# GpSimd makes the first normalisation's power ahead of three blocks of the adjacency's low parts

## The diff under test

In GpSimd's turn the power of the first normalisation (`find_first_deviation`) moves in front of the low parts of adjacency blocks 1 and 2, and block 2 moves behind the power of the second normalisation's second pair, beside block 3. No operation is added, removed or resized, and no semaphore count changes.

```diff
             def turn(m):
                 split = exists(m) and exists(m + 2)
-                if split:
-                    split_adj(m + 2, (1, 2))
                 if exists(m + 1):
                     find_first_deviation(m + 1)
+                if split:
+                    split_adj(m + 2, (1,))
                 if exists(m - 1) and not is_last(m - 1):
                     find_deviation(m - 1, 1)
                 if split:
-                    split_adj(m + 2, (3,))
+                    split_adj(m + 2, (2, 3))
                 if exists(m + 1):
                     add_bias(m + 1)
```

## The program it belongs to

```python
# x (16, 512, 256), adj (16, 512, 512), all weights 256 x 256
h = relu(einsum('bnm,bmf->bnf', adj, x) @ W0) * mask      # mask: rows of x that are not all zero
x = layernorm(x + h)                                      # the first normalisation
q, k, v = x @ Wq.T + bq, x @ Wk.T + bk, x @ Wv.T + bv
w = adj * exp(einsum('bqd,bkd->bqk', q, k))
w = w / sum(w, axis=2, keepdims=True)
x = layernorm(x + einsum('bqk,bkd->bqd', w, v))           # the second normalisation
```

## The kernel as it stood

| | |
|---|---|
| median of 3 runs | 425.79 us (424.85 to 426.12) |
| the profiled execution's own time | 425.17 us |
| its span | 423.3 us |
| TensorE matmul (PE) busy | 413.6 us, 98% |
| VectorE (DVE) busy | 342.0 us, 81% |
| ScalarE (ACT) busy | 286.8 us, 68% |
| GpSimd (POOL) busy | 207.3 us, 49% |
| chain that ended last, largest shares | PE 40%, POOL 16%, ACT 13%, DMA 13%, DVE 8% |

### Profiler output for the unedited kernel

The page is one execution under the profiler, slowest core; times in us unless marked ns, Lnnn a source line. Parts: engine busy times, 40 slices in busy tenths (PEclk is TensorE's granted clock), DMA queues, the critical chain, the costliest instruction groups (busy, mean ns, idle before and its releaser), DMA issues.

```text
span 423.3 us, 7579 instructions
## 1 busy us (share of the span) xinstructions
PE 413.6 (98%) x2576; PEld 372.0 (88%) x2576; DVE 342.0 (81%) x870; ACT 286.8 (68%) x597; POOL 207.3 (49%) x290
## 2 busy tenths in 40 slices
PE   8999999999999999999999999999999999999994
PEld 6898988989889798988989899898988989898994
DVE  4886869978697796978969698898888888788886
ACT  4685467875668767677776667878576786845582
POOL 3265383643926357383554837364482736531301
PEclk9999999999999999999999999999999999999999
DMA  7910614426163261815416173452517234130102
GB/s 258 326 51 11 189 51 143 156 64 186 50 178 121 76 181 45 227 72 148 153 58 192 51 185 115 134 161 67 187 50 198 103 120 130 51 101 0 51 0 101
DMA packets 32982, 50.17 MB, mean 119 GB/s; under 512 B 2864, under 2 KB 18480, under 8 KB 32944
## 3 DMA queue, kind: packets, MB, share of 16 engines
q1 hardware_dynamic: 32368, 49.17, 37.5%
q10 hardware_dynamic: 576, 0.52, 0.4%
HBM read 33.95 MB, written 15.73 MB: 117 GB/s over the span
## 4 chain that ended last, share of the span: by engine, by line
PE 40%; POOL 16%; ACT 13%; DMA 13%; DVE 8%; issue 5%; SPq 3%; DVEq 0%; POOLq 0%
PE psum L486 10%; PE psum L393 9%; PE psum L417 8%; POOL adj_l L994 8%; DMA x1t_f<-turned 7%; POOL x_l L987 5%; DMA turned<-x1s 5%; PE psum L470 5%; ACT x L624 4%; PE psum L379 4%; ACT x_abs L599 3%; SPq L275 3%; PE psum L347 3%; ACT x1t_h L633 2%; POOL rstd L1015 2%
## 5 line engine op out<-in xcount | busy, mean ns | idle before, releaser
L1033 POOL TENSOR_TENSOR x1b<-x,bv 128x256 f32<-128x256 f32 x64 | 45.1, 735 | 113.7 <-DVE wgt_l L888 111.9
L994 POOL TENSOR_TENSOR adj_l<-adj,adj_h 128x256 fp32r<-128x256 f32 x112 | 79.4, 743 | 0.0
L486 PE MATMUL psum<-v_h,wgt_h 128*128 128x258 f32 x240 | 68.2, 284 | 0.7 <-DVE wgt_l L888 0.6
L486 PE MATMUL psum<-v_l,wgt_h 128*128 128x258 f32 x240 | 67.7, 282 | 0.0
L486 PE MATMUL psum<-v_h,wgt_l 128*128 128x258 f32 x240 | 67.7, 282 | 0.0
L987 POOL TENSOR_TENSOR x_l<-xin,x_h 128x256 fp32r<-128x256 f32 x56 | 39.7, 741 | 38.4 <-ACT x_h L586 36.8
L624 ACT ACTIVATE x<-r,shift,mrstd 128x256 f32<-128x256 f32 x60 | 32.8, 593 | 28.5 <-DVE shift L816 28.5
L633 ACT ACTIVATE x1t_h<-x1t_f 128x512 fp32r<-128x512 f32 x28 | 16.2, 624 | 47.7 <-DMA x1t_f<-turned 47.7
L486 PEld LDWEIGHTS psum<-v_h,wgt_h 128*128 128x128 f32 x240 | 45.5, 190 | 2.2 <-issue 1.6
L417 PE MATMUL psum<-adj_h,x_h 128*128 128x512 f32 x120 | 46.7, 393 | 0.7 <-POOL x_l L1019 0.3
L393 PE MATMUL psum<-x1t_h,y_h 128*128 128x512 f32 x120 | 47.0, 392 | 0.2
(11 more groups left out here) (121 smaller groups left out, 1140.8 us busy)
## 6 DMA issues: line engine op xcount, KB each, us to landing
adj<-in_adj_t SPq DMA_DIRECT2D x64, 256.0 KB, 4.7
xin<-in_x SPq DMA_DIRECT2D x15, 512.0 KB, 3.3
out<-yout SPq DMA_DIRECT2D x15, 512.0 KB, 5.3
turned<-x1s SPq DMA_DIRECT2D x14, 512.0 KB, 2.9
x1t_f<-turned SPq DMA_DIRECT2D x56, 128.0 KB, 3.3
xin<-in_x ACTq DMA_DIRECT2D x4, 128.0 KB, 5.8
wq_f<-in_wq_bq SPq DMA_DIRECT2D x1, 258.0 KB, 5.8
wgt<-in_w SPq DMA_DIRECT2D x1, 256.0 KB, 4.9
```

The source lines that it names most:

```text
L486: last = nc.tensor.matmul(psum[:, q_bank(m)[q], 0:VCOLS], st[:, k, q * P:(q + 1) * P], mv[:, k, :], start=(k == 0 and n == 0), stop=(k == ...
L994: last = nc.gpsimd.tensor_tensor(adj_l[:, k, cols], adj[:, m % RING, k, cols], as32(adj_h[:, k, cols]), ALU.subtract)
L1033: last = nc.gpsimd.tensor_tensor(x1b[:, m % 2, k, :], x1[:, k, :], bv[:, :], ALU.add)
```

## A guess before measuring

The slower of two cycles, GpSimd-VectorE-ScalarE-DRAM (25.60 us) or TensorE (25.04 us), was taken to pace the kernel. Seven early rounds at 0.56 us give 3.9 us: 425.79 - 3.9 = 421.9 us, range 420.4 to 424.9.

## Measured

The kernel now needs 1.2% less time.

With the first power ahead of three blocks the kernel took 420.6 us (median of 5, 420.56 to 421.96), against 426.12 us (424.85 to 432.29) for the kernel before, of which two more executions (428.40 and 432.29 us) were taken since the first three; the ratio is 0.9875, 95% interval 0.9835 to 0.9915. It is faster by about 1.2%. All ratios here leave out executions more than 1.5% above the fastest of the same kernel, such as the one at 432.29 us. The profiled execution took 421.96 us against 425.17, its span is 420.1 us against 423.3.

What follows compares the result with a forecast made beforehand.

Steps and rivals of the forecast that it cites:

- two cycles: GpSimd, VectorE, ScalarE and DRAM transposition at 25.60 us a round beside TensorE at 25.04 us; the slower sets the pace.
- 0.56 us a round: In about seven early rounds, the first cycle's excess over TensorE's pace, predicted as the gain per round.
- only 1.65 us: Ahead of ScalarE's scaling: of 2.80 us moved, about 1.65 us comes through before ScalarE's order and TensorE's value products hold.
- the rest becomes slack: Early rounds: of the 1.65 us shortening, what exceeds the 0.56 us needed to reach TensorE's pace gains no time.
- Seven early rounds at 0.56 us: Early span, 27.82 to 207.02 us: falling to TensorE's pace saves 3.9 us together.
- The pace of the later rounds: TensorE's output products in the later chain recur every 25.04 us; these rounds have next to nothing to give.
- A power that waits for the variance: GpSimd: late variance delays queued adjacency blocks and TensorE's aggregation, 0.3 us in 13 rounds, 429.7 us; slower 0.06.
- Transfers that stretch by what was won: Earlier transposition meets adjacency loads and its transfers stretch, so no change, 425.8 us; within 0.3% 0.17.

## Afterwards

### Why the prediction was right

**What bounded the kernel.** The prediction said that two cycles run side by side, a chain through GpSimd, VectorE, ScalarE and the transposition through DRAM (25.60 us a round) and TensorE (25.04 us), and that the slower one sets the pace. That is the main cause of the measured fall from 426.12 to 420.6 us: with the change TensorE's output products come 24.975 us apart on the average of thirteen rounds on end, none over 25.01 us, and the other engines are gone from the chain that ended last, of which 93% is now TensorE. Putting the power one block later instead gave 447.14 us in its one execution; shortening the cycle at quite another link, by letting ScalarE split x ahead of its absolute sums with GpSimd's order untouched, gave 421.04 us, nearly as good as the change. So it is the cycle's length: about 1.6 us out of another link does the same.

**The cycle's length.** The chain of waits of the kernel before shows it (start, duration, what; us). The x split opens a round, the transfer back from DRAM lies in it:

```profile
54.77 2.84 POOL x_l L987 x4
...
72.17 3.03 DMA x1t_f<-turned
...
79.07 2.84 POOL x_l L987 x4
...
105.74 2.84 POOL x_l L987 x4
...
123.16 4.63 DMA x1t_f<-turned
...
131.66 2.83 POOL x_l L987 x4
```

One round is 79.07 - 54.77 = 24.30 us with a transfer of 3.03, the other 131.66 - 105.74 = 25.92 us with one of 4.63: 21.27 and 21.29 us without. Two more of the six rounds from 54.77 us on have 21.25 and 21.27 us, the other two 21.65. So in that order a transfer of over 3.7 us (3.3 in those two) put a round above TensorE's 24.975 us. TensorE followed: these are the first matmuls of four output products in its timeline of the kernel before (start, duration):

```profile
76.82 0.28 PE L470 MATMUL psum<-w_h,t_h 128*128 128x256 f32 x1
101.80 0.28 PE L470 MATMUL psum<-w_h,t_h 128*128 128x256 f32 x1
127.81 0.28 PE L470 MATMUL psum<-w_h,t_h 128*128 128x256 f32 x1
153.71 0.28 PE L470 MATMUL psum<-w_h,t_h 128*128 128x256 f32 x1
```

After the transfer of 3.03 us TensorE's round takes 24.98 us, after one of 5.02 us 26.01, after that of 4.63 us 25.90. All seven early rounds go this way: behind the three transfers of 3.0 to 3.4 us they take 24.98 to 25.02 us, behind the four of 4.4 to 5.0 us 25.37 to 26.28. The prediction's 0.56 us a round is thus an average of rounds that lose nothing and rounds that lose up to 1.3 us.

With the power behind one block more, one round, from 159.94 to 185.65 us, is 25.71 us with a transfer of 3.07, so 22.64 us without it: about 1.37 us more, which is the added block (5.58 - 4.20 = 1.38 us).

**What comes through.** Two of three blocks, 2.80 us, were taken from in front of the power, and the prediction let only 1.65 us through, since ScalarE's second value copy, and behind it TensorE's value products, would then hold the scaling. That held nearly as said: from one round of the trace before to one of the trace after, ScalarE's idle time ahead of the scaling went from 1.66 to 0.17 us, 1.49 us less. The last 0.17 us are VectorE's, which computes the shift behind a bias (c_key) that had waited 0.77 us for TensorE's value products; VectorE's wait for the first power itself fell from 24.8 to 0.4 us in all. GpSimd got 1.45 us of idle time back ahead of the power in that round, because the variance was not ready.

The prediction also said that 0.56 us a round is all that can be gained and that the rest becomes slack. With one block moved instead of two, two of four executions were already at 420.7 to 420.9 us, but the others took 424.64 and 426.09 us. So the slack is not idle: it covers rounds with slow transfers. One such round lies in the trace of the kernel after (GpSimd's timeline, then the chain of waits):

```profile
127.70 2.84 POOL L987 TENSOR_TENSOR x_l<-xin,x_h 128x256 fp32r<-128x256 f32 x4 [1.54 <-DVE x1t_l L804]
155.21 2.84 POOL L987 TENSOR_TENSOR x_l<-xin,x_h 128x256 fp32r<-128x256 f32 x4 [4.07 <-ACT x_h L586]
177.72 2.83 POOL L987 TENSOR_TENSOR x_l<-xin,x_h 128x256 fp32r<-128x256 f32 x4 [1.58 <-DVE x1t_l L804]
```

```profile
151.49 2.72 PE psum L470 x24
176.50 2.72 PE psum L470 x24
```

ScalarE waited 4.97 us there for the transfer back from DRAM, and the x split came 27.51 us after the one before it, yet TensorE's round took 25.01 us and the next split came 22.51 us later. In the kernel before, a round of 26.67 us of this cycle cost TensorE 1.0 us. That the two slow executions with one block moved had more such rounds is not shown: they were not traced.

**The sum.** Seven early rounds at 0.56 us, 3.9 us, was near: by the starts of TensorE's output products (50.54 to 229.09 us) these seven lost 178.55 - 7 x 24.975 = 3.7 us. What the sum lacked is a loss of 0.4 us in one later round (25.34 us) and a little before the first: in all, the traces show TensorE's same matmuls spread over 362.7 instead of 367.0 us, 4.3 us. The pace of the later rounds, taken as 25.04 us, still held that wait; without it it is 24.975. The medians differ by 5.5 us, 1.2 us more than that, and 420.6 us lies only 0.2 us above the lower end of the predicted range, 420.4 to 424.9. Of the executions that the ratios count, those of the kernel before reach 428.4 us beside the result and 431.32 us beside the experiments, while those of the kernel after end at 421.96. So other executions of the kernel before had more to lose than the profiled one, from which the sum was taken; where they lost it was not traced. That the size fell inside the range is in this part luck.

**The two ways it could have failed.** A power that waits for the variance and delays the low parts queued behind it did come about, 1.45 us in one round of the kernel after, but there the last low part ended at 189.74 us and the aggregation only began at 190.29 us, and TensorE's waits in the kernel after have none for a low part. Transfers that stretch by what was won did not take the gain back: a part of a transfer back from DRAM took 3.4 us to land in the median against 3.3 before, 5.8 at most against 5.0, and ScalarE waited 37.9 us for them in all against 47.7.

### What to carry to other kernels

When a chain of waits runs through many rounds without touching the busiest engine, take the time between two passes of the same operation and hold it against the busiest engine's own round: the difference, not the length of what you remove, is the gain. Look at single rounds too: here the average of 0.56 us hid rounds that lost nothing and rounds that lost 1.3. TensorE at 98% busy can still wait in many rounds; compare the starts of its matmuls with their usual distance. And an off-engine cycle with a transfer in it should be shorter than TensorE's round by more than the transfer's spread, wherever it is cheapest to shorten.

### What the runs showed of the hardware

Low parts of the adjacency that now run while VectorE works took up to 1.25 us, and VectorE's weights products too became slower. The views of the instructions by line of the kernel after (duration min/median/max in ns, first and last start):

```profile
L994 POOL TENSOR_TENSOR adj_l<-adj,adj_h x112: 727/740/1251, 31.7 to 363.5; 128x256 fp32r<-128x256 f32 x112
```

```profile
L914 DVE TENSOR_TENSOR wgt<-wgt,adj x60: 641/686/1310, 38.1 to 391.4; 128x512 f32<-128x512 f32 x60
```

Before, the longest were 768 and 695 ns with nearly the same medians; with ScalarE's x split moved instead, 762 and 694. A weights product was delayed by up to 1310 - 686 = 624 ns, which is less than one of GpSimd's low parts takes (740 ns). In sum GpSimd was busy 6.5 us longer on this line (85.9 against 79.4 us); TensorE did not wait for either. The Trainium skill, page "SBUF — State Buffer", section "SBUF: two separate sides", says that VectorE with two SBUF inputs and GpSimd hold a shared port pair exclusively, for a whole instruction. The trace agrees in that single instructions nearly double (1310 ns) while the median stays at 686 ns; no run here separates the port from other causes. Moving GpSimd's work is thus not neutral. What it costs where one of these engines bounds a kernel no run here shows.
